# Window attention: scores by row halves, values by column halves, inverted sums broadcast through DRAM, and q's last rotation sum on GpSimd

**Profile.** How to read it: one execution, slowest core, us unless ns; L and a number is a source line. 1 busy time by engine, 2 the same in 40 slices (tenths; PEclk the granted TensorE clock), 3 DMA queues, 4 the chain that set the end, 5 groups by cost and what they waited for, 6 DMA issues and landing times. The chain is left out here.

```text
span 3370.4 us, 60468 instructions
## 1 busy us (share of the span) xinstructions
PE 2949.9 (88%) x19752; PEld 2122.9 (63%) x19753; DVE 1791.6 (53%) x4705; ACT 1154.0 (34%) x2610; POOL 649.2 (19%) x674
## 2 busy tenths in 40 slices
PE   4877785999999188997999999799979999997998
PEld 1456685999999166664666666545446666664554
DVE  4764445111111599996777777432247777673343
ACT  1640030222222233332555555311135555553111
POOL 0000020222222033332122221101012122121121
PEclk9989875999999599997999999899989999998999
DMA  2037651555555611112101111111021101101111
GB/s 57 29 98 208 186 172 54 185 181 178 185 178 166 201 29 33 33 33 63 35 28 35 30 33 35 60 32 37 31 65 31 35 28 35 35 28 40 60 50 35
DMA packets 194722, 258.32 MB, mean 77 GB/s; under 512 B 17050, under 2 KB 169395, under 8 KB 194486
## 3 DMA queue, kind: packets, MB, share of 16 engines
q1 hardware_dynamic: 170796, 219.08, 20.6%
q10 hardware_dynamic: 16906, 18.88, 1.9%
q0 software_dynamic: 6912, 18.88, 1.8%
HBM read 216.51 MB, written 40.28 MB: 76 GB/s over the span
## 5 line engine op out<-in xcount | busy, mean ns | idle before, releaser
L238 POOL TENSOR_TENSOR win_inv_norm<-win_norm,win_minus_half 128x8 f32<-128x8 f32 x128 | 215.3, 1700 | 888.1 <-DVE win_norm L360 888.1
L280 ACT ACTIVATE win_probs<-win_masked,win_bias,win_q_gain 128x256 f32<-128x256 f32 x512 | 303.8, 598 | 8.5 <-issue 8.5
L509 PE MATMUL win_ps_s<-win_kT,win_qT 128*128 128x512 f32 x512 | 262.1, 615 | 26.3 <-DVE win_kT L377 21.0
L2325 PEld LDWEIGHTS expert_ps_h<-expert_xT,first_high 128*128 128x128 f32 x2304 | 270.5, 193 | 5.5 <-issue 1.9
L2325 PE MATMUL expert_ps_h<-expert_xT,first_high 128*128 128x128 f32 x2304 | 271.1, 277 | 1.3 <-DVE expert_xT L2289 0.7
L2344 PE MATMUL expert_ps_y<-first_low,expert_hT 128*128 x1152 | 260.4, 379 | 0.0
L538 PE MATMUL win_ps_o<-win_v,win_pT 128*128 128x64 f32 x2048 | 249.9, 270 | 0.0
L538 PEld LDWEIGHTS win_ps_o<-win_v,win_pT 128*128 128x128 f32 x2048 | 243.9, 192 | 0.0
L458 PE MATMUL win_ps_qk<-last_w_qkv,win_hT 128*128 128x512 f32 x512 | 235.6, 604 | 1.4 <-issue 1.4
L387 DVE CUSTOM_DVE_ANT_0 win_masked<-win_ps_s,win_mask 128x256 f32<-128x256 f32 x512 | 196.4, 421 | 63.1 <-issue 62.6
L2344 PEld LDWEIGHTS expert_ps_y<-first_low,expert_hT 128*128 128x128 f32 x1152 | 213.6, 190 | 25.8
(11 more groups left out here) (261 smaller groups left out, 5301.1 us busy)
## 6 DMA issues: line engine op xcount, KB each, us to landing
first_high<-expert_up SPq DMA_DIRECT2D x72, 1024.0 KB, 5.1
first_low<-taps_by_start SPq DMA_DIRECT2D x32, 576.0 KB, 4.9
first_low<-taps_by_start ACTq DMA_DIRECT2D x32, 576.0 KB, 5.2
first_low<-expert_down SPq DMA_DIRECT2D x8, 1024.0 KB
first_low<-out_rows SPq DMA_DIRECT2D x16, 512.0 KB, 8.7
win_rot<-rotary SPq DMA_DIRECT2D x64, 128.0 KB, 2.2
inner<-win_y SPq DMA_DIRECT2D x64, 128.0 KB, 1.7
ffn_x<-inner SPq DMA_DIRECT2D x16, 512.0 KB, 4.3
```

The costliest lines, as they stand in the source:

```text
L238: pool.tensor_tensor(inv_norm[:, a, :], norm2[:, a, :], minus_half[:, :], ALU.pow)\
L280: act.activation(probs[:, p % 2, j, :], masked[:, p % 2, j, :], ACT.Exp, bias=bias[:, p, j:j + 1], scale=q_gain[u][:, h:h + 1], accum_out= ...
L509: pe.matmul(ps_s[:, p % 2, :, :].rearrange("q j k -> q (j k)"), qT[:, p, :], kT[:, p, :, :, :].rearrange("d j a k -> d (j a k)"), start=Tr ...
L2325: mm = pe.matmul(ps_h[:, u, n, f * P:(f + 1) * P], w_up[u][:, k, cols], xT[u][:, k, :], start=(k == 0), stop=(k == KT - 1))
```

**Old kernel.**

| from the profile before | value |
|---|---|
| busy, whole span | TensorE 2949.9 us (88%), VectorE 1791.6 (53%), ScalarE 1154.0 (34%), GpSimd 649.2 (19%) |
| busy from 1900 to 2080 us (window tiles only) | TensorE 173.2 of 180 us, VectorE 128.5, ScalarE 97.2, GpSimd 40.4; granted clock 1.00 |
| one masking (VectorE, 128x256), one exponential (ScalarE, 128x256) | 0.42 us, 0.60 us |
| one product or sum of 128x512 on VectorE | 0.69 us |
| sum of squares per head (VectorE, 128x1024) | 1.21 us |
| a 128x512 copy or square on ScalarE | 0.59 to 0.60 us |
| GpSimd: product of 128x256, power of 128x8 | 0.72 us, 1.70 us |
| copies of the transposed k (VectorE, 2 of 64x512), gain of q (128x8) | 0.66 us each, 0.68 us |

**Task.**

```python
def local_attention(q, k, v):                 # 8 heads of 64, window 128
    bq = q.reshape(b, h, w, WINDOW, d) * QK_SCALE          # QK_SCALE = 8
    bk, bv = look_around(bk), look_around(bv)              # the window before and this one: 256 keys
    sim = jnp.einsum('bhwid,bhwjd->bhwij', bq, bk)
    sim = jnp.where(mask, -jnp.finfo(sim.dtype).max, sim)
    attn = jax.nn.softmax(sim, axis=-1)
    return jnp.einsum('bhwij,bhwjd->bhwid', attn, bv)

def _layer(x, ...):
    q, k, v = jnp.split(shift_token(x) @ wqkv, 3, axis=-1)     # 256 -> 3 x 512
    q, k = l2norm(q) * qs, l2norm(k) * ksc
    q, k = rotary_xpos(q, k)               # q * cos * scale + rotate_half(q) * sin * scale
    x = x + local_attention(q, k, v) @ wo  # 512 -> 256
    ...                                    # the gated feed-forward part
```

**Modification.** Scores: each head's product uses only its 64 rows (row half j) and 256 columns and writes a bank of its own; k is stored without zeros. The scores of a tile come in two batches of two pairs, and projections of q and k of the next tile are put behind them. Values: v is the stationary operand and the transposed probabilities stream, so that the output comes out transposed, with the pair's two heads in the two column halves; the transposes of o and their copy go away. The inverted sums now vary along the free axis: they are transposed (8x128), stored to DRAM, and read back broadcast over 64 partitions each, and VectorE multiplies the output by them. The last sum of q's rotation moves from VectorE to GpSimd; the two products by sine become one with a reversed half; q's factor 8 moves into the square's scale and the floors; x is transposed a tile earlier; several buffers become double.

```diff
+                def spread(t, u, pair):
+
+                    wait(sp, inv_sb, t)
+                    wait(sp, oT_done, t - 2)
+                    sp.dma_start(inv_rows[u], inv_turned[u][:, :]).then_inc(inv_stored[u], DMA)
+                    sp.wait_ge(inv_stored[u], (pair + 1) * DMA)
+                    for j in (0, 1):
+                        rows = inv_rows[u].rearrange("(o p j) q -> j o p q", o=1, j=2)[j]
+                        sp.dma_start(inv_wide[u][j * HEAD_DIM:(j + 1) * HEAD_DIM, :, :],
+                                     rows.to_broadcast([HEAD_DIM, PAIRS, P])).then_inc(inv_spread[u], DMA)
+
+                def step(t, u):
+                    reload(t, u)
+                    store(t - 1, 1 - u)
+                    load_res(t + 1, 1 - u)
...
+                        wait(pool, cos_done, t, 1)
+                        wait(pool, sin_done, t, 1)
+                        wait(pool, qT_ps, t - 1)
+                        pool.tensor_tensor(turned[:, 0, :, :], by_cos[:, 0, :, :], by_sin[:, 0, :, :], ALU.add)\
+                            .then_inc(q_rotated.sem, 1)
+
                         wait(pool, norm_floor, t)
-                        wait(pool, k_done, t - 1)
-                        wait(pool, gain, t - 1)
+                        wait(pool, k_done, t - 2)
+                        wait(pool, exp_done, t - 2)
                         for a in (1, 0):
-                            pool.tensor_tensor(inv_norm[:, a, :], norm2[:, a, :], minus_half[:, :], ALU.pow)\
+                            pool.tensor_tensor(inv_norm[u][:, a, :], norm2[:, a, :], minus_half[:, :], ALU.pow)\
                                 .then_inc(norm_inv.sem, 1)
 
...
+                def square(t, a):
+
                     wait(act, normed2, t - 1)
-                    for a in (0, 1):
-                        wait(act, qk_ps, t, a + 1)
-                        act.activation(squares[:, a, :], ps_qk[:, a, :], ACT.Square).then_inc(squared.sem, 1)
+                    wait(act, qk_ps, t, a + 1)
+                    act.activation(squares[:, a, :], ps_qk[:, a, :], ACT.Square, scale=(0.125, 1.0)[a])\
+                        .then_inc(squared.sem, 1)
...
                 def tile(t, u, i, more):
-                    if not first(t):
-                        turned_o(t - 1)
-                    wait(act, inv_done, t - 1)
                     exps(t, u, 0)
-                    if more:
-                        turned_h(t + 1)
                     exps(t, u, 1)
+                    if more:
+                        square(t + 1, 0)
                     pT_copy(t, 0)
                     exps(t, u, 2)
                     if more:
-                        square(t + 1)
+                        square(t + 1, 1)
                     pT_copy(t, 1)
                     exps(t, u, 3)
                     pT_copy(t, 2)
                     if more:
                         turned_q(t + 1)
                     pT_copy(t, 3)
+                    if more and not before_last(t):
+                        turned_h(t + 2, u)
                     if more:
                         keep_v(t + 1, 1 - u)
...
                     wait(dve, rot_ready, t)
-                    wait(dve, turned_done, t - 1, a + 1)
-                    q4 = ps_qk[:, a, :].rearrange("p (h d) -> p h d", h=HEADS)
+                    wait(dve, (q_rotated, k_rotated)[a], t - 1)
                     H2 = HEAD_DIM // 2
+                    halves = [P, HEADS, 2, H2]
                     tab = rot_s[u][:, :, :].rearrange("p (a b) d -> p a b d", a=2)
-                    dve.tensor_tensor(by_cos[:, a, :, :], q4, tab[:, a, 0:1, :].to_broadcast([P, HEADS, HEAD_DIM]), ALU.mult)\
+                    dve.tensor_tensor(by_cos[:, a, :, :], ps_qk[:, a, :].rearrange("p (h d) -> p h d", h=HEADS),
+                                      tab[:, a, 0:1, :].to_broadcast([P, HEADS, HEAD_DIM]), ALU.mult)\
                         .then_inc(cos_done.sem, 1)
-                    for n, (to, of) in enumerate(((0, H2), (H2, 0))):
-                        dve.tensor_tensor(by_sin[:, a, :, to:to + H2], q4[:, :, of:of + H2],
-                                          tab[:, a, 1:2, to:to + H2].to_broadcast([P, HEADS, H2]), ALU.mult)\
-                            .then_inc(sin_done.sem, 1)
-                    wait(dve, cos_done, t, a + 1)
-                    wait(dve, sin_done, t, 2 * a + 2)
-                    if a == 0:
-                        wait(dve, qT_ps, t - 1)
-                    else:
+                    dve.tensor_tensor(by_sin[:, a, :, :].rearrange("p h (b d) -> p h b d", b=2),
+                                      ps_qk[:, a, :].rearrange("p (h b d) -> p h b d", h=HEADS, b=2)[:, :, ::-1, :],
+                                      tab[:, a, 1:2, :].rearrange("p o (b d) -> p o b d", b=2).to_broadcast(halves), ALU.mult)\
+                        .then_inc(sin_done.sem, 1)
+                    if a == 1:
+                        wait(dve, cos_done, t)
+                        wait(dve, sin_done, t)
                         wait(dve, k_done, t - 1)
-                    dve.tensor_tensor(turned[:, a, :, :], by_cos[:, a, :, :], by_sin[:, a, :, :], ALU.add)\
-                        .then_inc(turned_done.sem, 1)
+                        dve.tensor_tensor(turned[:, 1, :, :], by_cos[:, 1, :, :], by_sin[:, 1, :, :], ALU.add)\
+                            .then_inc(k_rotated.sem, 1)
...
                 def turned_k(t, u):
                     wait(dve, kT_ps, t)
                     wait(dve, s_ps, t - 1)
-                    for j in (0, 1):
-                        half = slice(j * HEAD_DIM, (j + 1) * HEAD_DIM)
-                        dve.tensor_copy(kT[half, :, j, u, :], ps_T[half, 1, :, :]).then_inc(kT_sb.sem, 1)
-
-                def mask_pair(t, u, i, p, which):
-                    wait(dve, s_ps, t, p + 1)
+                    dve.tensor_copy(kT[:, :, u, :], ps_T[:, 0, :, :]).then_inc(kT_sb.sem, 1)
+
+                def mask_pair(t, u, p, which):
+                    wait(dve, s_ps, t, p // 2 + 1)
...
+                def invert_total(t, u):
+                    wait(dve, exp_done, t)
+                    dve.reciprocal(inv_total[u][:, :], total[u][:, :]).then_inc(inv_done.sem, 1)
+
+                def turned_inv(t, u):
+                    wait(dve, inv_ps, t)
+                    wait(dve, oT_done, t - 2)
+                    dve.tensor_copy(inv_turned[u][:, :], ps_T[0:HEADS, 1, 0, :]).then_inc(inv_sb.sem, 1)
+
+                def scale_o(t, u, pair):
+                    dve.wait_ge(inv_spread[u], (pair + 1) * 2 * DMA)
+                    wait(dve, pv_done, t)
+                    wait(dve, y_ps, t - 1)
+                    dve.tensor_tensor(oT[:, :, :], ps_o[:, :, :], inv_wide[u][:, :, :], ALU.mult).then_inc(oT_done.sem, 1)
 
...
                 def tile(t, u, i, more):
                     which = 2 if first(t) else u
-                    mask_pair(t, u, i, 0, which)
-                    mask_pair(t, u, i, 1, which)
-                    mask_pair(t, u, i, 2, which)
+                    mask_pair(t, u, 0, which)
+                    mask_pair(t, u, 1, which)
+                    mask_pair(t, u, 2, which)
+                    mask_pair(t, u, 3, which)
+                    if not first(t):
+                        scale_o(t - 1, 1 - u, i + u - 1)
+                    if more:
+                        rotate(t + 1, 1 - u, 0)
+                    if more:
+                        norms(t + 1)
                     if not first(t):
                         add_residual(t - 1, 1 - u, i + u - 1)
-                    mask_pair(t, u, i, 3, which)
-                    if more:
-                        rotate(t + 1, 1 - u, 0)
-                    if more:
-                        norms(t + 1)
                     if more:
                         rotate(t + 1, 1 - u, 1)
+                    invert_total(t, u)
                     if more:
                         normalise_k(t + 1, 1 - u)
-                    wait(dve, exp_done, t)
-                    dve.reciprocal(inv_total[:, :], total[:, :]).then_inc(inv_done.sem, 1)
+                    turned_inv(t, u)
...
-                def scores(t, p):
-                    if p < 2:
-                        wait(pe, s_masked, t - 1, 2 * p + 6)
+                def scores(t, b):
+
+                    if b == 0:
+                        wait(pe, s_masked, t - 1)
                     else:
-                        wait(pe, s_masked, t, 2 * p - 2)
-                    pe.matmul(ps_s[:, p % 2, :, :].rearrange("q j k -> q (j k)"), qT[:, p, :],
-                              kT[:, p, :, :, :].rearrange("d j a k -> d (j a k)"), start=True, stop=True)\
-                        .then_inc(s_ps.sem, 1)
+                        wait(pe, s_masked, t, 4)
+                    for p in (2 * b, 2 * b + 1):
+                        for j in (0, 1):
+                            half = slice(j * HEAD_DIM, (j + 1) * HEAD_DIM)
```

(181 more changed lines are left out.)

85 lines of the change are left out of this document (27 added, 58 removed).

**Forecast.** TensorE was taken to set the window stage's pace: 13.3 us work + 3.2 us waits = 16.5 us per tile, 1.75 us less; 112 us over 64 tiles, less some 7 us for layer ends, gives 3266 us, range 3195 to 3335.

**Outcome.** The kernel now needs 1.5% less time.

The changed kernel takes 3319.74 us (median of 4, 3318.4 to 3320.06) against 3371.35 us: 51.6 us less, ratio 0.9848 with a 95% interval of 0.9831 to 0.9865. The forecast was 3266 us, 105 us less; the direction came, and half of the size.

A forecast was written before the change was run, and what follows sets the result against it.

The forecast's parts named there:

- the way through DRAM: Before the output scaling: store and broadcast of 1.7 and 2.8 us plus issue, some 6 us, fit into about 8 us.
- 13.3 us of TensorE work per tile: Window stage: about 17.1 us of matmuls fall to about 13.3 us through halved scores and values and dropped transposes of o.
- wait of the second scores for the masks: TensorE in the window stage: waits 0.6 us per tile for the first masks before the second scores.
- wait for the scaled output: TensorE in the window stage: waits 0.5 us per tile for the scaled output.
- wait of the V projection for the residual sum: TensorE before the V projection: about 1.6 us per tile, as the residual sum stands behind norms and ScalarE's second square.
- wait at the small transposes: TensorE in the window stage: waits 0.5 us per tile around the small transposes.
- That halves overlap: Window-stage scores: if row halves overlap as column halves do in the chunk stage, scores fall from 3.4 to 1.7 us.
- strongest way to a slower kernel: DRAM round trip takes some 12 us, holding VectorE and TensorE: tile 19.5 us, 3450 us in all; slower had chance 0.12.
- The ends of the two layers: Ends of the two layers: they get longer, taking some 7 us off the 112 us gained over 64 tiles.
- GpSimd's sum: Last sum of q's rotation, moved from VectorE to GpSimd: ends before it is needed; VectorE sheds about 2 us in all.

**Why the forecast had the direction and missed half of the size.**

**What the time came from.** The changed kernel takes 51.6 us less than before (3319.7 against 3371.4 us), and the scores' products on the two row halves of TensorE, which run side by side, are what this gain needs. With the scores alone put back to the whole array it took 3406.9 us, 87 us more, and 36 us more than the kernel before. The rest of the change (values on column halves, no transposes of the output, the way through DRAM, the new order), with the scores back on the whole array, was a net loss as ordered. What the column halves of the values give by themselves was not measured.

**The step that failed: 13.3 us of TensorE work per tile.** The forecast added 13.3 us of products and 3.2 us of waits to a tile of 16.5 us, 1.75 us less than before. It summed the products at the pace of a stream that is already running, and the changes of the array's shape stood at nothing in it. The measured tile of 17.20 us holds 14.5 us of work and 2.7 us of waits (a wait here is the distance between two starts less the bare time of the products between them, where a semaphore was waited for):

| per tile, us | forecast | measured |
|---|---|---|
| TensorE's work | 13.3 | 14.5 |
| wait of the second scores for the masks | 0.6 | 0.1 at most (0.4 in every second tile) |
| wait for the scaled output | 0.5 | 0.16 |
| wait of the V projection for the residual sum | 1.6 | 1.53 |
| wait at the small transposes | 0.5 | 0.87 |
| tile | 16.5 | 17.2 |

Every second tile takes 17.44 us. The missing 1.2 us is mostly changes of the array's shape. One tile has six on which no wait of more than 0.1 us falls: into and out of each of the two score batches and the values. With two unused 64-row products put into the k projection of each tile, four more changes, the kernel took 3382.5 us, against 3343.7 us with the same products on all 128 rows; the stretch grew by 0.63 us, 0.16 us a change. Six of these are 1.0 us. That counts the values at the price measured for row halves; for column halves the timeline alone speaks: 0.16 us more than the bare pace in the transposes of k in front of the values, 0.17 us in the values themselves (1.89 us, 1.72 us bare), and 0.05 us in the two transposes of x behind them (the other 0.10 us there went when the scores were put back on the whole array). The other 0.2 us stands behind waits: the output and the V projection take 1.83 us each behind theirs (1.72 us bare), and the output projection took 1.73 us in a run where it did not wait. The 8-column transpose of the sums changes the shape too, but a wait for ScalarE stands on either side of it, so no run shows what its changes cost.

The weight loads show what comes with a change. With the unused products on the whole array, the weights of the first of them started to load 0.43 us ahead of it, under the product before; with the same products on 64 rows they started 0.01 us ahead. At the six changes of the tile, too, the first load of the new shape starts no more than 0.01 us ahead of its product.

The Trainium skill says on its page "TensorEngine Tiling (Array Packing)", under "Key Properties", that changing the tiling mode, not just the tile, drains TensorE. These runs fit that, at 0.16 us a change; they show the time and the late weight loads and not the drain itself, and the page gives no figure.

**That halves overlap** was taken from column halves in another stage and held for row halves: eight records of 256 columns took 1.06 us where the pace of one after the other is 1.72 us. It is not the full factor of two, because each batch of 0.86 us of streaming pays for a change.

**The waits.** The forecast's walk through the new order found the largest one rightly: the residual sum stood behind the sum of squares on VectorE, and the V projection, in the same PSUM bank, waited 1.5 us for it. Moving the sum ahead of the norms took the kernel to 3282.7 us, 37 us less. So the wait lay on the loop, and it is where much of the freed time went: TensorE lost 1.7 us of scores, 1.7 us of values and 0.4 us of transposes per tile, and paid 1.2 us of work beyond the bare pace, mostly changes of shape, and about 1.6 us of longer waits (2.7 us, against 18.2 less 17.1 us before); some 1.0 us a tile is left, and 0.9 us on average over both kinds of tile. The other waits were forecast 0.5 us too long together, which hid part of the error in the work.

**The way through DRAM** did not take the 12 us that the forecast named as its strongest way to a slower kernel. The broadcast landed in 3.1 us (2.8 us were taken from an older broadcast), and in the loop the scaling followed the last masking without a wait for it; behind the last tile of each layer, where nothing else was left to do, 4.9 and 4.8 us showed, from the end of the copy of the transposed sums to the start of the scaling (the forecast had some 6 us for this way). The ends of the two layers cost some 5 us net (62 tile steps of 0.9 us less the 51.6 us measured; 7 us were forecast).

**GpSimd's sum** had no part in it. With the sum back on VectorE the kernel took 3322.1 us, the same within the measurement: in this order of the work VectorE had waited 0.75 us for a square at that place, and the 0.69 us of the sum fell into it.

**What to carry to other kernels.**

When products are split over halves of the array, count the changes of shape in TensorE's list and price each (0.16 us here): of the 1.72 us that the halves of the scores could save per tile, 1.36 us stayed (87 us over 64 tiles). By that price batches should be long and stand next to products of the same shape; no run here tried other batches. When one engine's work is cut on a loop that several engines share, follow the buffers it writes next: here a small sum in another engine's list, placed behind a long one, held the freed engine 1.5 us a tile, and moving two lines was worth 37 us. A wait can be missing from the matmul rows: the 0.3 us in front of k's transposes shows only in the row of their weight loads. An operation moved off an engine at a place where that engine waits anyway brought nothing here.

**What was not expected of the hardware.**

A change between whole-array and 64-row products cost TensorE 0.16 us each time, with the granted clock at 1.00 and no semaphore wait in the matmul rows. The first weight load of the new shape started with its product, where a load of an unchanged shape started 0.43 us ahead of its own. Behind waits, too, a row of products took longer than without one: the output projection 1.83 us against 1.73 us.
